# A post-norm decoder layer on one core: VectorE's steps on SBUF pairs moved or replaced, gates in place, new engine orders

**Profiler page.** How to read it: one execution, slowest core, us unless ns; L and a number is a source line. 1 busy time by engine, 2 the same in 40 slices (tenths; PEclk the granted TensorE clock), 3 DMA queues, 4 the chain that set the end, 5 groups by cost and what they waited for, 6 DMA issues and landing times. The chain is left out here.

```text
span 381.3 us, 7580 instructions
## 1 busy us (share of the span) xinstructions
PE 300.0 (79%) x2354; PEld 232.7 (61%) x2355; DVE 240.9 (63%) x602; ACT 193.0 (51%) x488; POOL 196.5 (52%) x173
## 2 busy tenths in 40 slices
PE   4988569999999799788899987330899999999800
PEld 3443357767776477465765665220799888898700
DVE  4934076889999989999899898532034434435500
ACT  4541653447384363464544424120558777788610
POOL 7001034666667848668477576542004564665661
PEclk9996788999999899999899999655599999999955
DMA  6931010101034010000000000004646575666200
GB/s 158 388 121 29 0 58 0 57 2 55 2 126 174 7 57 28 5 26 30 0 9 23 0 31 2 28 28 112 182 104 162 173 186 154 179 167 169 65 19 0
DMA packets 21335, 29.69 MB, mean 78 GB/s; under 512 B 4306, under 2 KB 10790, under 8 KB 21175
## 3 DMA queue, kind: packets, MB, share of 16 engines
q1 hardware_dynamic: 17958, 24.59, 22.1%
q0 software_dynamic: 2400, 4.30, 3.4%
q10 hardware_dynamic: 944, 0.38, 0.4%
HBM read 24.43 MB, written 5.29 MB: 78 GB/s over the span
## 5 line engine op out<-in xcount | busy, mean ns | idle before, releaser
L1055 POOL TENSOR_TENSOR E<-E,re 128x1024 f32<-128x1024 f32 x31 | 73.0, 2359 | 32.7 <-DVE re L862 32.6
L408 PE MATMUL ps<-E,cst 128*128 128x128 f32 x512 | 64.7, 283 | 3.5 <-ACT E L592 3.5
L408 PEld LDWEIGHTS ps<-E,cst 128*128 128x128 f32 x512 | 60.7, 196 | 7.4 <-ACT E L592 5.2
L592 ACT ACTIVATE E<-E 128x1024 f32<-128x1024 f32 x32 | 33.9, 1058 | 42.1 <-DVE E L852 41.9
L1018 DVE SCALAR_TENSOR_TENSOR rsd<-ps,xr 128x128 f32<-128x128 f32 x39 | 13.7, 351 | 59.0 <-PE ps L552 58.9
L534 PE MATMUL ps<-xrT,late 128*128 128x128 f32 x312 | 45.7, 293 | 5.5 <-ACT xrT L707 4.5
L399 PE MATMUL ps<-qbd,kt 64*128 64x512 f32 x128 | 36.3, 648 | 13.7 <-DVE re L862 13.5
L534 PEld LDWEIGHTS ps<-xrT,late 128*128 128x128 f32 x312 | 40.9, 205 | 8.3 <-issue 3.5
L1130 POOL DMA_INDIRECT out<-ot,tix x39 | 39.0, 1000 | 12.7 <-issue 10.4
L552 PE MATMUL ps<-sz,late 128*128 x312 | 44.5, 287 | 0.0
L724 ACT ACTIVATE late<-ps,late 128x128 f32<-128x128 f32 x156 | 44.4, 374 | 0.0
(11 more groups left out here) (160 smaller groups left out, 490.6 us busy)
## 6 DMA issues: line engine op xcount, KB each, us to landing
late<-in_w1b SPq DMA_DIRECT2D x39, 258.0 KB, 2.7
xr<-expert_lists SPq DMA_DIRECT2D x39, 65.0 KB, 2.0
E<-in_x_t SPq DMA_DIRECT2D x8, 256.0 KB, 6.9
qbd<-in_ctx_t SPq DMA_DIRECT2D x8, 256.0 KB, 7.1
xk<-in_x_tok SPq DMA_DIRECT2D x8, 256.0 KB, 3.0
ct_in<-in_ctx_t SPq DMA_DIRECT2D x8, 256.0 KB, 3.0
sz<-in_w SPq DMA_DIRECT2D x1, 2048.0 KB, 10.3
out<-ot,tix POOLq DMA_INDIRECT x39, 2.6
```

Of the source, the lines that this page charges most:

```text
L408: last = mm(ps[:, 2 * (j % 2), 0:P], ident, E[:, j, h, :], start=(h == 0), stop=(h == H - 1))
L592: A(E[:, j, :, :], E[:, j, :, :], ACT.Exp).then_inc(S["exp_ready"], 1)
L1055: G.tensor_tensor(E[:, j, :, :], E[:, j, :, :], re[:, j % 2, :].unsqueeze(1).to_broadcast([P, H, P]), ALU.mult).then_inc(S["attn_ready"], 1)
```

**Starting point.**

| | before |
|---|---|
| median of 3 runs | 381.88 us |
| profiled execution | 383.15 us, its span 381.3 us |
| TensorE (PE) busy | 300.0 us, 79% |
| VectorE (DVE) busy | 240.9 us, 63% |
| ScalarE (ACT) busy | 193.0 us, 51% |
| GpSimd (POOL) busy | 196.5 us, 52% |
| mean granted TensorE clock | 0.896 |

**Task.**

```
# gate block: the scan's input is constant, so y is one (256 x 128) table for all sequences
x1 = layernorm(x + (y * silu(x @ Wz.T)) @ W_out.T)
# attention over ctx; the softmax runs over the 8 HEADS (axis=1), not over the keys
scores = q @ k.T / 4                       # 8 heads of 16
attn = softmax(scores, axis=1)
x2 = layernorm(x1 + (attn @ v) @ W_O.T)
# routing: best of 8 experts per token
logits = (x2 @ w_red) @ normalized(wg).T
best, score = argmax(softmax(logits)), max(softmax(logits))
out = layernorm(x2 + score * (gelu(x2 @ w1[best] + b1) @ w2[best] + b2))
```

**Patch.**

1. Norms: the five small steps on the statistics become four `bn_aggr` and one negated `tensor_reduce` on VectorE; epsilon is added on GpSimd.
2. Routing: the product with the ranks, the one-hot comparison, the running counts and the index go to GpSimd. The list's base address comes in through TensorE's sum of positions, which moves to the bank `W0`.
3. Gates: all products are in place in `sz`; units 2 to 7 are multiplied by GpSimd in the first two rounds.
4. Every engine's order is redrawn, with one more round (`UN + 3`). The last gates and keys are placed among the first rounds, and some early loads change places.

```diff
-            for a in range(-2, UN + 2):
+            for a in range(-2, UN + 3):
...
+            sp.dma_start(sm[:, :], small).then_inc(S["skip_in"], 16)
+            sp.dma_start(wz[:, :], wz_t).then_inc(S["gate_in"], 16)
             sp.dma_start(wgs[:, :], wg).then_inc(S["router_in"], 16)
             sp.dma_start(wred[:, :], wred_t).then_inc(S["router_in"], 16)
-            sp.dma_start(sm[:, :], small).then_inc(S["skip_in"], 16)
-            sp.dma_start(wz[:, :], wz_t).then_inc(S["gate_in"], 16)
+            early(0)
             sp.dma_start(wqkvo[:, :, :], wqkvo_t).then_inc(S["qkvo_in"], 16)
-            early(0)
...
# TensorE
                     at_least(pe, S["x2T_copied"], u - 3)
+                    at_least(pe, S["placed"], u - 3)
...
-                    pos = ps[:, 3, 0:UB * NE]
-                    mm(pos, before[:, :], oh[:, :, :], start=True, stop=False, **kw)
+                    pos = W0[:, 0:UB * NE]
+                    mm(pos, ones_b[:, :], base_b[:, :], start=True, stop=False, **kw)
+                    mm(pos, before[:, :], oh[:, :, :], start=False, stop=False, **kw)
...
             def unit(a):
-                positions(a - 2)
-                project(a - 1)
                 head_sum(a, 1)
+                turn_x1(a + 1)
                 score(a, 2)
                 queries(a + 1)
+                if a == -1:
+                    gates(UN - 1)
+                    keys(UN - 1)
+                positions(a - 2)
                 score(a, 3)
                 mix(a + 2)
+                context(a, 0)
                 values(a + 1)
-                context(a, 0)
                 head_sum(a, 2)
                 head_sum(a, 3)
                 score(a + 1, 0)
-                context(a, 1)
                 turn_x2(a - 1)
                 score(a + 1, 1)
-                context(a, 2)
                 route_logits(a - 1)
...
-                turn_x1(a + 2)
+                context(a, 1)
+                context(a, 2)
                 context(a, 3)
                 head_sum(a + 1, 0)
+                project(a)
...
# ScalarE
             def unit(a):
+                head_queries(a)
+                if a == 0:
+                    gate(UN - 1)
+                    copy_keys(UN - 1)
+                    nc.scalar.preload_act_table_set("exp_and_others")
+                exps(a - 1, 2)
+                copy_values(a)
+                exps(a - 1, 3)
+                normed_x2(a - 2)
+                copy_x2T(a - 2)
                 exps(a, 0)
+                keep_x1(a)
+                route_exp(a - 2)
                 copy_context(a - 1)
-                route_exp(a - 2)
-                copy_x1T(a + 1)
                 exps(a, 1)
...
+                normed_x1(a + 1)
+                if a == -1:
+                    gate(UN - 2)
+                    copy_keys(UN - 2)
                 copy_x1T(a + 1)
...
# VectorE
-                variance(st, mv, ve[:, :], done)
+                for b in range(UB):
+                    last = V.bn_aggr(mv[:, b, :], st[:, b, :])
+                link(last)
+                V.tensor_reduce(nm[:, :], mv[:, :, 0:1], AX.X, ALU.add, negate=True).then_inc(done, 1)
...
             def unit(a):
-                if a < 0:
-                    early_gate(a + 2)
+                if a == -1:
+                    early_gate(0)
+                    early_gate(1)
+                    router()
+                shift(a - 1, 2)
+                maximum(a - 1, 3)
+                shift(a - 1, 3)
+                ln1(a + 1)
+                if a == -1:
+                    router_kept()
+                inverse(a - 1, 2)
+                inverse(a - 1, 3)
+                if a == UN:
+                    last_weights()
+                maximum(a, 0)
+                shift(a, 0)
+                best_logit(a - 2)
                 maximum(a, 1)
-                best_logit(a - 2)
+                best_rank(a - 2)
                 shift(a, 1)
-                choose(a - 2)
+                gate_score(a - 2)
+                count(a - 2)
                 inverse(a, 0)
-                own_positions(a - 2)
                 ln2(a - 1)
                 inverse(a, 1)
                 maximum(a, 2)
...
+                own_positions(a - 2)
# GpSimd
             def gate(u):
-                if real(u) and u >= 2:
...
+                if u == 2:
+                    pool.wait_ge(S["g_ready"], 2)
+                pool.wait_ge(S["z_gated"], u + 1)
+                for c in range(2):
+                    last = G.tensor_tensor(sz[:, u, c, :].rearrange("p (b l) -> p b l", b=UB),
+                                           sz[:, u, c, :].rearrange("p (b l) -> p b l", b=UB),
+                                           yd[:, c, :].unsqueeze(1).to_broadcast([P, UB, P]), ALU.mult)
...
+                    G.tensor_scalar(ve[:, :], mv[:, :, 1], EPS, None, ALU.add).then_inc(S["ln1_eps"], 1)
+                    pool.wait_ge(S["ln1_eps"], u + 1)
...
+            def onehots(u):
+
+                if real(u):
+                    pool.wait_ge(S["best"], u + 1)
+                    at_least(pool, S["placed"], u)
+                    G.tensor_tensor(below[:, :, :], rank.rearrange("p (t e) -> p t e", t=UB),
+                                    r4[:, 1, :].unsqueeze(2).to_broadcast([P, UB, NE]),
+                                    ALU.subtract).then_inc(S["below"], 1)
+                    pool.wait_ge(S["below"], u + 1)
+                    G.tensor_scalar(oh[:, :, :], below[:, :, :], 0.0, None, ALU.is_equal).then_inc(S["onehot"], 1)
...
             def unit(a):
-                gate(a + 2)
-                normalize(a, 0)
+                if a == -2:
+                    gate(2)
+                ln2_power(a - 1)
                 normalize(a, 1)
-                ln2_power(a - 1)
-                ln1_power(a + 2)
+                places(a - 2)
+                scatter(a - 2, 0)
                 normalize(a, 2)
                 normalize(a, 3)
-                scatter(a - 2)
+                ranks(a - 1)
+                ln1_power(a + 2)
+                if a == -2:
+                    for u in range(3, UN - 1):
+                        gate(u)
+                if a == -1:
+                    gate(UN - 1)
+                onehots(a - 1)
+                scatter(a - 2, 1)
+                normalize(a + 1, 0)
```

More of the change, by code:

```diff
@@ L128, in decoder_program @@
         xk = sb("xk", [P, 2, UT]); ct_in = sb("ct_in", [P, 2, UT])
-        sz = sb("sz", [P, UN, 2, UT]); g = sb("g", [P, 2, UT])
+        sz = sb("sz", [P, UN, 2, UT])
         w2s = sz[:, 0:UN // 2, :, :].rearrange("p u c t -> p (u c t)")
-        xs = sb("xs", [P, UB, P]); st = sb("st", [P, UB, 6]); mv = sb("mv", [P, 4, UB])
+        xs = sb("xs", [P, UB, P]); st = sb("st", [P, UB, 6]); mv = sb("mv", [P, UB, 2]); nm = sb("nm", [P, UB])
         ve = sb("ve", [P, UB]); rs = sb("rs", [P, UB]); nb = sb("nb", [P, UB])
-        xs2 = sb("xs2", [P, UB, P]); st2 = sb("st2", [P, UB, 6]); mv2 = sb("mv2", [P, 4, UB])
+        xs2 = sb("xs2", [P, UB, P]); st2 = sb("st2", [P, UB, 6]); mv2 = sb("mv2", [P, UB, 2]); nm2 = sb("nm2", [P, UB])
         ve2 = sb("ve2", [P, UB]); rs2 = sb("rs2", [P, UB]); nb2 = sb("nb2", [P, UB])
@@ L172, in decoder_program @@
             "router_mm "
-            "z_ready z_gated g_ready mixed ln1_var ln1_rstd ln1_shift x1_ready x1_kept x1T_ready "
+            "z_ready z_gated g_ready mixed ln1_var ln1_eps ln1_rstd ln1_shift x1_ready x1_kept x1T_ready "
             "x1T_copied q_ready qbd_ready k_ready k_copied v_ready v_copied "
             "scores shifted exp_ready summed recip_ready attn_ready ctx_ready ctx_copied "
-            "proj ln2_sum ln2_var ln2_rstd ln2_shift x2_ready x2T_ready x2T_copied logits diff_ready "
-            "gate_exp onehot pos_ready idx_ready pads_out pad_ready counts table_ready "
+            "proj ln2_sum ln2_var ln2_eps ln2_rstd ln2_shift x2_ready x2T_ready x2T_copied logits diff_ready "
+            "gate_exp ranked best below onehot counted pos_ready placed score_ready seen_ready idx_ready pads_out pad_ready counts table_ready "
             "dve act pool rowT rowT_copied hidden gelu y_ready res_ready var3 rstd3 "
@@ L258, in _ @@
                 if n == UN // 2 + 1:
-                    sp.wait_ge(S["g_ready"], UN // 2)
+                    sp.wait_ge(S["mixed"], UN // 2)
                     sp.dma_start(w2s, w2).then_inc(S["experts_in"], 16)
@@ L331, in keys, with router_turn @@
                 mm(ps[:, 5 + 2 * (u % 2), :], wqkvo[:, 1, :], ck[:, u, :], start=True, stop=True).then_inc(S["k_ready"], 1)
-            def router():
+            def router_turn():
                 pe.wait_ge(S["router_norm"], 2)
@@ L338, in router, with router_product @@
                 tr(W2[0:16, 0:NE], g8[:, 0:16], ident[0:NE, 0:NE]).then_inc(S["wg_turned"], 1)
+            def router_product():
                 pe.wait_ge(S["wgT_ready"], 1)
@@ L349, in mix @@
                     at_least(pe, S["x2T_copied"], u - 3)
```

(110 more changed lines are left out.)

24 lines of the change are left out of this document (6 added, 18 removed).

**Outcome.** Faster: a run takes 7.2% less time than it did.

The changed kernel takes 355.54 us (median of 4 runs, 355.09 to 357.0), against 383.04 us for the kernel before in the same session. The ratio is 0.9281, 95% interval 0.9234 to 0.9329: 7.2% faster. The prediction was 363 us, between 354 and 374.

A forecast was written before the change was run, and what follows sets the result against it. The prediction took VectorE as closest to full in the attention units, with TensorE limiting what its relief brings. It summed 381.9 - 17 (units) - 4 (start) + 2 (last routing) to about 363 us, between 354 and 374.

The forecast's parts named there:

- The waiting steps cost VectorE about 4.3 us per unit: Attention units: small norm and routing steps on VectorE wait during GpSimd's 2.4 us products; removing them frees about 4.3 us.
- The replacement of five small norm steps by four aggregations and a reduction: Norms on VectorE: the four aggregations and small reduction were taken as even with the five small steps they replace.
- A unit takes 21.6 us and will end near 19.3 us, 2.3 us less, over about 7.5 units: 17 us: Attention units: each shortens from about 21.6 to near 19.3 us, 2.3 us over about 7.5 units, 17 us saved.
- TensorE, busy 18.4 us of a unit, sets the floor: Attention units: TensorE, busy about 18.4 us of a unit, keeps part of VectorE's 4.7 us from coming through.
- The start gains about 4 us: Start: first norm's factors are ready at 30.9 us, ScalarE normalizes at 40.86; the new order gains about 4 us.
- The loss to the early gates: Start: the early gates were to take back part of the 4 us gain; no separate size was given.
- About 2 us are lost to the last unit's routing, which crosses to GpSimd and back: End of the units: the last unit's routing now crosses to GpSimd and back, about 2 us lost.
- The expert stage is untouched: Expert stage, after about 260 us: claimed untouched by the change, with no term in the sum.
- The way to the slower side, 3 us of new waits per unit from the hops between VectorE and GpSimd: Units: new orders and routing hops add a 3 us wait each, giving about 391 us; chance of slower 0.05.

The follow-up runs named there:

- the six variants: The six follow-up kernels: five edit the changed kernel and one the kernel before, in small steps, added steps or gate places; measured from 354.81 to 368.73 us.

**Why the prediction was right, and where its terms missed.**

The forecast was a gain of about 19 us, to 363 us; it is 27.5 us by the medians (383.04 to 355.54), inside the range that was given. The main cause was named rightly: small steps of VectorE on SBUF, most of them with two SBUF inputs, which stand still until a GpSimd product of 2.36 us ends. With only those steps replaced in the old kernel, orders and gates as they were, the kernel took 364.96 us, against 381.57 us for the old kernel measured beside it, and the stretch of the units fell from 186.5 to 166.0 us, 20.5 of the 21.6 us that the whole change saves there. With the steps put back into the changed kernel it took 368.73 us.

- **"The waiting steps cost VectorE about 4.3 us per unit."** The cause was right, the size too large. Three steps waited: the first of the norm's arithmetic, the routing's index product (L939), and the index addition (L945), of which the kernel before shows over 70 to 235 us

```profile
L945 DVE TENSOR_SCALAR idx<-r 128x4 uint32<-128x4 f32 x5 | 4.8, 955 | 0.0
```

  Over all eight units their waits come to 25.1 us, 3.1 per unit, as several of them find GpSimd free. VectorE's busy time fell from 168.25 us in 186.4 us of units to 140.64 in 165, 3.5 us per unit. The replacement of five small norm steps by four aggregations and a reduction was even, as forecast: each takes about 0.16 us. That the time was waiting and not work is shown by one added 128x4 step per norm: with two SBUF inputs it made the changed kernel 364.52 us, as a reduction of one it left it at 354.81 us.
- **"A unit takes 21.6 us and will end near 19.3 us, 2.3 us less, over about 7.5 units: 17 us."** The cause was right and both ends were off. 21.6 us was the distance of the last two second norms alone; the whole stretch is 186.5 us for 8 units, 23.3 us each. The unit now takes 20.6 us, so it gained 2.7 us, over 8 units and not 7.5: 21.6 us. That the term came out as near as 17 us is partly luck: the ends were 1.7 and 1.3 us too short, and most of that cancels in the difference.
- **"TensorE, busy 18.4 us of a unit, sets the floor."** The right engine: it is busy 25.00 of 25 us in four windows after. The size was read from one window scaled by the short unit, and the 0.9 us from 18.4 to 19.3 were given without a reason. Over the whole stretch before, TensorE was busy 165.5 us, 20.7 per unit; after, 157.6 us, 19.7 per unit, and the unit stops at 20.6. With the steps alone replaced it is busy for 124.0 of 125 us, which is why the new orders add little in the units.
- **TensorE's clock, for which the forecast has no term.** VectorE's waits opened gaps of 2.7 us on TensorE, and behind two of the three the granted clock fell to its lower level for about 3.4 us. In the units that made about 10.2 us at the lower level before and 3.4 after. The same four gate matmuls took 3.78 us at the lower level and 1.88 at the upper one in the start of the kernel before; an estimate from this is 3.4 us of the 7.9 us by which TensorE's busy time fell.
- **"The start gains about 4 us."** It gained 8.8 us, the term most out of proportion. The first normalization starts at 29.33 us and no longer at 40.86, and 8.8 of these 11.5 us reach the first maximum. The step that the forecast left out is the clock: over the start its mean was 0.87 before and 0.96 after, which is about 13.5 us at the lower level against 3.4, so up to some 5 us of the 8.8 are TensorE's clock (an estimate, as TensorE is not awaited all the time). The loss to the early gates is real but small: with the gates back inside the units and a clock of 1.00 the first maximum comes at 39.80 us; three other kernels with the early gates and a clock of 1.00 have it at 41.11 to 41.92. The rest of the way to the changed kernel's 43.16 us goes with its stretch at the lower clock.
- **"About 2 us are lost to the last unit's routing, which crosses to GpSimd and back."** 21.9 us became 23.7: 1.8 us. The size was right. Most of it is one wait, less the crossing itself than a queue: in front of the last counts VectorE waits 2.39 us after and 0.28 before, as GpSimd adds up the counts only behind two scatters (224.29 to 226.61 us).
- **"The expert stage is untouched."** Its code is, but it took 123.4 us after and 121.0 before. TensorE's wait for ScalarE's copy of the tokens grew by 3.0 us, and with it a wait of VectorE for an output store to end, before and after (the last numbers are us in total, times, longest):

```profile
PE ps L534 <- ACT xrT L707: 4.5, 12, 0.7
DVE tix L1029 <- DMA out<-ot,tix: 3.3, 5, 1.7
```

```profile
PE ps L546 <- ACT xrT L725: 7.5, 13, 1.9
DVE tix L1049 <- DMA out<-ot,tix: 4.7, 4, 1.7
```

  In the six variants TensorE's wait was 7.2 to 7.3 us where the stage took 122.4 to 123.9 us, and 5.2 to 6.0 where it took 121.4 to 122.9. What sets the pace of the stores differently from kernel to kernel is open.
- **The way to the slower side, 3 us of new waits per unit from the hops between VectorE and GpSimd.** It did not come. (Its 391 us are reached only without the start's 4 us: 381.9 - 17 + 8 x 3 + 2; with them it is 387.) After, VectorE's idle time in the units is 11.7 us in front of the reciprocal, behind TensorE; in front of the routing's maximum of the logits and its positions it is about 1.4 us between 65 and 210 us.

So the cause was right, and the misses were 21.6 instead of 17 us in the units, 8.8 instead of 4 in the start, 1.8 instead of 2 lost in routing, and 2.4 us of the expert stage that were not forecast; the clock, which has a part in the first two, was no term of the sum. 21.6 + 8.8 - 1.8 - 2.4 is 26.2 us, the difference of the profiled spans.

What the orders are worth depends on the steps. In the stretch of the units they gain 7.4 us while the waiting steps are there (186.5 to 179.1) and 1.1 us once they are gone (166.0 to 164.9). The steps gain 20.5 us in the old orders and 14.2 in the new. The two gains do not add, as the steps alone already bring the unit to where TensorE has almost no gaps. Part of the 7.4 us may be that the early gates no longer run straight into attention products and lengthen the waits, and that TensorE spent 6.8 us of the units at the lower clock with the steps put back, where it spent 10.2 before; neither was tried alone. The kernel with the steps put back still gained 3.1% on the kernel before, most of it in the start: its first maximum is at 41.11 us.

**What to carry to other kernels.**

Look for a tiny VectorE step whose mean is far above that of its neighbours of the same size, and see whether it ends when a GpSimd instruction ends. Such a step costs the rest of the GpSimd product, whatever its own size, and the next product too where one follows without a gap; replace it by one that reads one SBUF tensor by reduction or aggregation, or give it to GpSimd, and do this before redrawing the orders. Measure a unit over the whole stretch, never from the last two marks, and take the next engine's busy time over the same stretch as the floor, with its granted clock beside it: a wait that opens gaps on TensorE can cost its clock as well.

**What the hardware showed that was not expected.**

- The wait is the rest of the product. The added 128x4 step with two inputs took 165 to 166 ns when GpSimd ran no product (nine of 16) and otherwise until the product's end, 0.90 to 2.28 us. Two inputs of four elements per partition waited for nearly a whole product of 2.35 us.
- A waiting step is not let in between two products that follow each other. In the kernel before three such steps took 3.42 to 3.43 us, through the end of a gate product and the whole attention product behind it.
- Not every GpSimd step is waited for. In the kernel before, a VectorE step with two inputs from one SBUF tile took 0.16 us at 245.88, inside GpSimd's power step of 128x4 (245.76 to 246.80); with both kinds of steps put back into the changed kernel the same happened at 227.39. GpSimd's spans are rough, and why these do not wait is open.
- A slow small step costs the kernel nearly as much as it waits, even with room on its engine. The added steps were busy 13.5 us for 12 of them, where 12 x 0.17 is 2.0, and the units grew by 9.5 us, though VectorE was busy only 110.1 of 125 us without them. TensorE's clock has a part in it: in the units it was at its lower level for 10.2 us with the added steps and for 3.4 without.
- Some steps with one SBUF input wait too. The index addition of the kernel before took 0.14 us six times and 2.18 us twice, each time to the end of an attention product (115.48 against 115.46 us, 167.54 against 167.52). In the start of the changed kernel, VectorE's timeline shows

```profile
22.87 1.10 DVE L822 TENSOR_SCALAR g<-wgs,g 8x16 f32<-8x16 f32 x1
23.89 0.16 DVE L824 TENSOR_SCALAR base_b<-cst 128x32 bf16<-128x32 f32 x1
...
29.27 1.27 DVE L839 COPY pr<-wr 128x8 f32<-128x8 f32 x1
```

while GpSimd runs

```profile
22.68 2.50 POOL L1085 TENSOR_TENSOR sz<-sz,yd 128x512 f32<-128x512 f32 x2 [11.94 <-DVE sz L903]
...
29.25 9.84 POOL L1085 TENSOR_TENSOR sz<-sz,yd 128x512 f32<-128x512 f32 x8
```

  A copy of 128x8 took 1.27 us, about the length of one of the eight gate products that began with it (9.84 / 8 is 1.23 us); L822 ended at 23.97, the first of its two gate products at about 23.93. L824, which began as that product ended, took 0.16 us. The Trainium skill, page "SBUF — State Buffer", section "Who interferes with whom", names `copy`, `cast` and `tensor_scalar` as instructions that can take the shared port although they have one input, when their operands meet certain conditions, and `tensor_reduce` as one that never contends on trn2. The trace agrees: the copy and two of the `tensor_scalar` steps waited, and the added reductions took 157 to 165 ns in all 16 places, seven of them inside a product. Which operands make a one-input step wait was not tried.
